# Stage two of a routed feed-forward kernel: the second GELU written to PSUM instead of SBUF

## The diff under test

The second GELU of a chunk is written over its own input in PSUM. VectorE reads it from there. The SBUF buffers `full` are gone. TensorE may overwrite a bank only when VectorE has read it, so its wait in front of the first layer is on `low_done` in place of `gelu_done`, with the same count.

```diff
-        full = [*(in_patches(TILE, "p (c s) -> p (c s)", c=1) for c in range(FC - 1)), raw[:, 0]]
...
-                    wait(pe, gelu_done, k * FC + (c + 1 - FC))
+                    wait(pe, low_done, k * FC + (c + 1 - FC))
...
-                    act.activation(hidden[:, 0, c, :], ps_g[c][:], ACT.Gelu).then_inc(high_done, 1)
-                    act.activation(full[c], ps_g[c][:], ACT.Gelu).then_inc(gelu_done, 1)
+                    act.activation(hidden[:, 0, c, :], ps_g[c], ACT.Gelu).then_inc(high_done, 1)
+                    act.activation(ps_g[c], ps_g[c], ACT.Gelu).then_inc(gelu_done, 1)
...
-                dve.tensor_tensor(hidden[:, 1, c, :], full[c], hidden[:, 0, c, :].bitcast(F32), ALU.subtract).then_inc(low_done, 1)
+                dve.tensor_tensor(hidden[:, 1, c, :], ps_g[c], hidden[:, 0, c, :].bitcast(F32), ALU.subtract).then_inc(low_done, 1)
```

## The computation

```python
# h: tokens of 128 images x 197 positions, 128 channels; first a patch embedding and a state-space layer (stage one)
x = layernorm(h)
raw = einsum('bnd,de->bne', x, w_gating)          # 6 experts, each token goes to one of them
...
xn = layernorm(expert_in, gamma)
hidden = gelu(einsum('ebcd,edh->ebch', xn, w1), approximate=False)   # 128 -> 512
expert_out = einsum('ebch,ehd->ebcd', hidden, w2)                    # 512 -> 128
out = einsum('ebcd,bnec->bnd', expert_out, combine)
h = h + out
```

## Where the time went without the edit

| what | value |
|---|---|
| time, median of 3 runs | 844.66 us (843.96 to 848.07) |
| profiled execution: its own time, and its span | 844.43 us, 842.6 us |
| busy, share of the span | TensorE (PE) 97%, VectorE (DVE) 80%, ScalarE (ACT) 55%, GpSimd (POOL) 76% |
| chain that ended last | PE 94%, DVE 2%, DMA 1%, ACT 1%, POOL 1%, issue 1% |
| second GELU of a chunk (L863), mean | 592 to 621 ns |
| subtraction (L1315), mean | 692 ns |

### Profiler output for the unedited kernel

One profiled execution on the slowest core, in us unless ns is written; L12 is line 12 of the kernel. 1 busy time (PEld: TensorE's weight loads), 2 busy tenths in 40 slices (PEclk: granted clock), 3 DMA queues, 4 the chain that ended last, 5 costly groups with the idle time before them and its releaser, 6 DMA issues.

```text
span 842.6 us, 21475 instructions
## 1 busy us (share of the span) xinstructions
PE 813.4 (97%) x6076; PEld 757.2 (90%) x6076; DVE 676.5 (80%) x2995; ACT 465.8 (55%) x1044; POOL 641.0 (76%) x762
## 2 busy tenths in 40 slices
PE   6999999999999999999999779999999999999994
PEld 6999999999999999999999757888888888888884
DVE  4687888788888888888788878788878887888783
ACT  2334444443344345335434357888788878887883
POOL 0168878887888788778877778888877787778776
PEclk8999999999999999999999899999999999999998
DMA  7535545454444534543541544678787877878771
GB/s 227 174 132 171 188 160 169 148 187 171 151 156 178 180 142 160 204 153 141 195 172 36 149 112 133 218 256 297 238 295 261 295 260 270 289 261 286 250 284 33
DMA packets 69121, 163.94 MB, mean 195 GB/s; under 512 B 10381, under 2 KB 44681, under 8 KB 55746
## 3 DMA queue, kind: packets, MB, share of 16 engines
q1 hardware_dynamic: 55398, 136.67, 47.7%
q0 software_dynamic: 12960, 26.26, 9.5%
q10 hardware_dynamic: 704, 0.40, 0.2%
HBM read 77.48 MB, written 28.84 MB: 126 GB/s over the span
## 4 chain that ended last, share of the span: by engine, by line
PE 94%; DVE 2%; DMA 1%; issue 1%; ACT 1%; POOL 1%; SPq 0%; POOLq 0%; DVEq 0%; ACTq 0%
PE ps_h L517 21%; PE ps_oo L539 6%; PE ps_bu L600 6%; PE ps_oo L542 5%; PE ps_oo L541 5%; PE ps_h L518 5%; PE ps_oo L653 5%; PE ps_oo L650 5%; PE ps_oo L651 5%; PE ps_bu L605 3%; PE ps_rank L682 3%; PE ps_h L673 3%; PE ps_ut L575 3%; PE ps_bu L653 2%; PE ps_bu L651 2%; PE ps_bu L650 2%
## 5 line engine op out<-in xcount | busy, mean ns | idle before, releaser
L1522 POOL DMA_INDIRECT out<-xm,place_i x208 | 249.0, 1197 | 63.3 <-issue 50.5
L1357 POOL DMA_INDIRECT lists<-rows,dest x197 | 198.5, 1008 | 55.5 <-issue 46.3
L789 ACT ACTIVATE u_b<-h_b,nmr,rs 128x128 f32<-128x128 f32 x197 | 81.3, 482 | 251.2 <-DVE nmr L1182 251.2
L517 PE MATMUL ps_h<-wm,xm 128*128 128x128 f32 x1568 | 209.2, 277 | 4.4 <-DMA wt<-pos 4.4
L517 PEld LDWEIGHTS ps_h<-wm,xm 128*128 128x128 f32 x1568 | 193.2, 193 | 4.6 <-issue 4.6
L1315 DVE TENSOR_TENSOR hidden<-xm,hidden 128x512 fp32r<-128x512 f32 x156 | 103.7, 692 | 59.7 <-ACT xm L863 59.7
L1341 POOL TENSOR_TENSOR rows<-ve,half_t 128x8 f32<-128x8 f32 (+1 forms) x50 | 82.1, 1642 | 4.2
L518 PE MATMUL ps_h<-wt,xt 81*128 81x128 f32 x392 | 76.3, 276 | 0.0
L653 PE MATMUL ps_oo<-hidden,w_t 128*128 128x512 f32 x176 | 70.2, 399 | 1.0 <-DVE hidden L1315 0.9
L650 PE MATMUL ps_oo<-hidden,w_t 128*128 128x512 f32 x176 | 69.9, 397 | 0.0
L651 PE MATMUL ps_oo<-hidden,w_t 128*128 128x512 f32 x176 | 69.5, 395 | 0.0
(11 more groups left out here) (283 smaller groups left out, 2185.9 us busy)
## 6 DMA issues: line engine op xcount, KB each, us to landing
w_t<-w_all SPq DMA_DIRECT2D x55, 1024.0 KB, 4.8
xm<-x_main SPq DMA_DIRECT2D x49, 1024.0 KB
xm<-lists SPq DMA_DIRECT2D x44, 264.0 KB, 5.8
xt<-x_tail SPq DMA_DIRECT2D x49, 152.0 KB
out<-xm,place_i POOLq DMA_INDIRECT x208
lists<-rows,dest POOLq DMA_INDIRECT x197, 3.5
raw<-w SPq DMA_DIRECT2D x12, 256.0 KB, 6.1
xm<-lists SPq DMA_DIRECT2D x16, 132.0 KB
```

Of the source, the lines that this page charges most:

```text
L517: pe.matmul(ps_h[:, rows_t], xm[:, XSLOT[q], c, rows_t], wm[:, c, :], start=(c == 0), stop=False)
L789: last = act.activation(u_b[:, t, :], h_b[:, XSLOT[slot(q, 1)], t, :], ACT.Identity, bias=nmr1[:, t:t + 1], scale=rs1[:, t:t + 1])
L1357: pool.indirect_dma_start(out=lists, out_offset=bass.IndirectOffsetOnAxis(ap=dest[:, qs, t:t + 1], axis=0), in_=rows[:, qs, t, R_H:R_H + L ...
L1522: pool.indirect_dma_start(out=out, out_offset=bass.IndirectOffsetOnAxis(ap=place_i[:, v, j:j + 1], axis=0), in_=res[:, v, j, :], in_offset ...
```

## Measured

The edit hardly moved the run time (-0.39%).

| what | before | after |
|---|---|---|
| time, median of 12 runs | 844.38 us (841.31 to 848.58) | 842.05 us (840.47 to 843.01) |
| profiled execution: its own time, and its span | 844.43, 842.6 us | 841.50, 839.7 us |
| busy GpSimd (POOL) over the span | 641.0 us (76%) | 588.8 us (70%) |

The ratio is 0.9961, 95% interval 0.9946 to 0.9975: the change makes the kernel faster by 0.25 to 0.54%.

What follows compares the result with a forecast made beforehand. TensorE was taken as the bound, with 4.4 us of waits for low parts recoverable; 10 to 50 ns over 50 tiles gave 0.5 to 2.5 us, partly hidden, about 1.5 us, hence 843.2 us, range 838.5 to 848.5.

Steps and rivals of the forecast that it cites:

- TensorE sets the pace, so only its waits can come back: From 620 to 700 us TensorE's matmuls are busy all 80.00 us; the gain is bounded by 4.4 us of waiting.
- A shorter chain from GELU to low part gives 0.5 to 2.5 us: On each tile's last chunk, a GELU into PSUM saves 10 to 50 ns over 50 tiles; about 1.5 us after hiding.
- The subtraction hardly changes, 9 ns: VectorE's subtraction takes 683 ns with one operand in PSUM against 692 ns from SBUF, 9 ns per chunk.
- The new wait for the bank is off the path: Banks come free some 0.7 us later, after the subtraction, yet before TensorE's next first-layer product needs them; no cost.
- The buffers taken away were not contended by anything on the path: Nothing on the path contended for the removed SBUF buffers of the second GELU; no size given.
- The other side, an in-place GELU slowed by 0.1 us, 854.7 us: Reading and writing one bank slows two chained GELUs, 0.2 us per tile, 10 us over 50 tiles; slower by over 0.5%: 0.11.

## Review

### Why the prediction's number held and its reason did not

The kernel became faster by 0.39% (842.05 us against 844.38, ratio 0.9961, interval 0.9946 to 0.9975) because VectorE's subtraction no longer takes both operands from SBUF, and so no longer holds up GpSimd, whose scatter of the results fell from 1197 to 977 ns. With that half of the change alone (the GELU still written to SBUF, the subtraction taking the products in PSUM, which have no GELU in them) the kernel took 841.56 us beside 843.86 for the kernel before. With the other half alone (the GELU written over the products, the subtraction left with two SBUF operands) it took 846.58.

- **TensorE sets the pace, so only its waits can come back.** This held for the steady tiles: the last 48 of the 51 intervals between the tiles (from one tile's copy of its product out of PSUM to the next's) take 310.77 us together before and after. But it was no statement on the end. Behind the last product GpSimd still has eight scatters to issue at 1.28 us each, and how far it lags at that point goes straight into the time. The prediction had no term for this, and this is where the step failed. The lag was 2.35 us before and 0.87 after; the stretch from the last copy of y to the end fell from 12.1 to 10.6 us.
- **A shorter chain from GELU to low part gives 0.5 to 2.5 us.** This step failed. The GELU written to PSUM is shorter in the trace for two of the four chunks (601 ns against 620 for the second chunk, 600 against 621 for the fourth), yet the GELU behind it starts later: from the start of the third chunk's second GELU to the next it was 0.48 us in the median of the tiles before, and is 0.52 after. The 0.04 us lost there outweigh the 0.02 won on the last chunk. Over the tiles, the idle of the loads that wait for low parts was 4.4 us before, 4.1 after, 5.4 with the GELU's half of the change alone, and 3.1 with the subtraction's half alone. Without the one early interval of the next point, it rose from 3.4 us before to 4.0 after. The Trainium skill says in "ScalarE: Activation LUTs", "Step-by-step: what each stage is for", that ScalarE writes faster to PSUM than to SBUF. The means of the second and last chunk agree (601 and 600 ns against 620 and 621); no run here shows the kernel gaining by it.
- **The subtraction hardly changes, 9 ns.** Right for the mean (687 ns after, 692 before), and misleading. Where GpSimd computed its plan, single subtractions took 0.98 us before, and TensorE waited for them: one interval between tiles, early in stage two, took 7.12 us, and 6.45 after the change. In that one interval the loads idled 1.0 us for low parts, against under 0.1 after: a part of the 4.4 us of idle that the prediction read as a matter of the GELU.
- **The new wait for the bank is off the path.** Right: after the change TensorE is busy 80.00 of 80 us as before, and none of the waits of its first-layer products names the subtraction.
- **The buffers taken away were not contended by anything on the path.** This is the step that decided, and it was wrong: the buffers themselves were on no path, but reading them held up GpSimd. Before, a scatter that began while a subtraction was running took 1.43 us on the mean (99 of them), the others 0.99 (109). After the change the means are 0.97 and 0.98 us. The Trainium skill says in "SBUF — State Buffer", "Who interferes with whom", that a VectorE instruction with two SBUF inputs contends with a GpSimd instruction that reads SBUF. This trace agrees, with 1.43 us against 0.99 for the scatter, whose rows and places lie in SBUF; which of these reads was held up is not shown. For GpSimd's small arithmetic it shows the hold-up in both directions: three operations took 2.57 us against 1.38, and a subtraction beside them 0.98 us against 0.69. The scatters did not slow the subtraction (689 ns where one began inside it, 692 over all).
- **The other side, an in-place GELU slowed by 0.1 us, 854.7 us.** It did not come: the in-place GELU took 593 to 601 ns. With the GELU's half of the change alone the kernel lost 0.3% (interval 0.1 to 0.5%), some 2.5 us where that rival had 10.

The time came out within 1.2 us of the forecast by luck, since two terms of about the same size changed places: about 1.5 us from a chain that returned nothing, and 0.67 + 1.49 us from a contention that was not seen. With the change in the last four tiles alone, only the end became shorter (10.6 us from the last copy of y; the early interval stayed long, at 7.27); with the change in all the others, the early interval became shorter (6.46 us), and the end as well (10.8 us), because the lag had been worked off long before. The other 0.75 us between the two profiles lie in stage one, where the change does nothing and TensorE's granted clock, from 476 to 482 us, averaged 0.58 before and 0.90 after. Two things stay open: whether the change has any part in that, and why the executions lie closer together after it (840.47 to 843.01 us against 841.31 to 848.58).

### What to carry to other kernels

When an operand of VectorE moves from SBUF to PSUM, look at GpSimd's rows first, its scatters and its small arithmetic, and not only at VectorE's own mean; compare those that begin inside a VectorE operation with the others. An engine that lags behind costs nothing in the steady part, where its buffers cover it, and is paid at the end of the kernel; read there when its last work was ready and when it began. And split a change in two halves before believing in either: here one half gave the whole gain and the other gave a little back.

### What the runs showed of the hardware

- A VectorE subtraction of 128x512 fp32 with two SBUF operands stretched GpSimd's indirect DMA from 0.97 to as much as 2.01 us; with one operand in PSUM none took over 1.22 us. The mean went from 1197 to 977 ns.
- Which of the two starts first decides. Before the change 94 of the 99 scatters that began inside a running subtraction took 1.19 to 2.01 us, and 73 of them ended 0.84 to 0.86 us after it. The other five began within 22 ns of the subtraction's start and took 0.97. The 26 that began with no subtraction running, and beside which one then began, took 0.97 on the mean and at most 0.99.
- GpSimd's small arithmetic stretched as well, and the subtraction with it: three operations on 1x228 took 2.57 us before and 1.38 after, and the longest subtraction 1.08 us before and 0.71 after.
- The scatters of stage one, issued by the same engine, did not change (1008 and 1005 ns): there VectorE's program is as before.
- A GELU that writes over its own PSUM bank takes 593 to 601 ns on the mean of a chunk, one from PSUM to SBUF 592 to 621, but the activation behind it starts some 0.04 us later (0.52 against 0.48 us from start to start).
